# The final part of an input check goes from ScalarE to VectorE, and the verdict ahead of the last sum

**Profile.** The page is one execution under the profiler, slowest core; times in us unless marked ns, Lnnn a source line. Parts: engine busy times, 40 slices in busy tenths (PEclk is TensorE's granted clock), DMA queues, the critical chain, the costliest instruction groups (busy, mean ns, idle before and its releaser), DMA issues. The chain is left out here.

```text
span 209.6 us, 3520 instructions
## 1 busy us (share of the span) xinstructions
PE 157.7 (75%) x1484; PEld 141.6 (68%) x1484; DVE 138.5 (66%) x198; ACT 20.4 (10%) x38; POOL 13.2 (6%) x29
## 2 busy tenths in 40 slices
PE   0795595799999394987949195864939587599973
PEld 0485594699999383876939185754938477499972
DVE  2611189999999591937649192765829285599994
ACT  2060287200000000000000000000000000000043
POOL 6000000000110101010010101010110500000000
PEclk9996589699999878596999979997996969789999
DMA  7999999999999999999999999999999898999991
GB/s 209 275 288 263 247 203 231 207 210 224 207 230 207 230 203 234 195 242 195 231 203 234 199 219 219 215 224 207 231 199 238 191 246 191 209 215 207 212 239 35
DMA packets 4070, 45.42 MB, mean 217 GB/s; under 512 B 608, under 2 KB 992, under 8 KB 1888
## 3 DMA queue, kind: packets, MB, share of 16 engines
q0 software_dynamic: 3344, 41.95, 94.2%
q1 hardware_dynamic: 720, 3.39, 4.3%
HBM read 86.76 MB, written 0.52 MB: 416 GB/s over the span
## 5 line engine op out<-in xcount | busy, mean ns | idle before, releaser
L402 DVE TENSOR_TENSOR seen<-seen,ring 128x2560 uint32<-128x2560 uint32 x30 | 84.7, 2822 | 43.6 <-DMA ring<-x_stream 43.1
L489 PE MATMUL acts<-w_parts,ring 128*128 128x193 bf16 x1008 | 94.6, 255 | 1.8 <-SPq L200 1.7
L489 PEld LDWEIGHTS acts<-w_parts,ring 128*128 128x128 bf16 x1008 | 90.8, 101 | 3.5 <-SPq L200 2.3
L489 PE MATMUL dirgen<-w_parts,ring 128*128 128x193 bf16 (+1 forms) x304 | 41.1, 292 | 36.9 <-DMA ring<-x_stream 20.2
L489 PEld LDWEIGHTS dirgen<-w_parts,ring 128*128 128x128 bf16 (+1 forms) x304 | 31.1, 113 | 45.9 <-DMA ring<-x_stream 21.2
L291 ACT ACTIVATE junk<-ring,minus_one 128x1536 bf16<-128x1536 uint16 (+1 forms) x2 | 2.3, 1148 | 163.1 <-DMA ring<-x_stream 163.1
L226 POOL DMA_DIRECT2D ring<-x_stream x14 | 7.6, 546 | 132.0 <-DVE seen L402 84.9
L519 PE MATMUL acts<-lin_block,w 128*128 128x128 f32 x26 | 5.2, 352 | 4.5 <-DMA w<-w_pairs 4.5
L364 DVE TENSOR_REDUCE sums_dg<-dirgen 128x128 f32<-128x384 f32 x16 | 8.6, 537 | 0.0
L351 DVE TENSOR_TENSOR w_rest<-acts,w_parts 128x512 f32<-128x512 f32 (+1 forms) x4 | 2.4, 592 | 9.1 <-ACT w_parts L278 8.8
L519 PEld LDWEIGHTS acts<-lin_block,w 128*128 128x128 f32 x26 | 4.7, 264 | 4.7 <-DMA w<-w_pairs 4.7
(11 more groups left out here) (58 smaller groups left out, 69.5 us busy)
## 6 DMA issues: line engine op xcount, KB each, us to landing
ring<-x_stream POOLq DMA_DIRECT2D x14, 2560.0 KB, 38.6
ring<-x_stream POOLq DMA_DIRECT2D x2, 1280.0 KB, 38.0
w<-w_pairs SPq DMA_DIRECT2D x1, 2048.0 KB, 21.3
ring<-x_stream POOLq DMA_DIRECT2D x2, 640.0 KB, 34.8
ring<-x_stream POOLq DMA_DIRECT2D x2, 384.0 KB, 35.7
w<-w_pairs SPq DMA_DIRECT2D x1, 576.0 KB, 3.7
out<-out_sb SPq DMA_DIRECT2D x1, 480.0 KB, 6.0
ring<-x_stream POOLq DMA_DIRECT2D x1, 256.0 KB, 37.6
```

Source lines behind the costliest of these rows:

```text
L402: nc.vector.tensor_tensor(seen[:, :], seen[:, :], ring[:, n % RING, :].bitcast(U32), ALU.bitwise_or).then_inc(checked, 1)
L489: return nc.tensor.matmul(region[:, t, 0:MOVING], entries, w_parts[rows, slot, 0:MOVING], start=start, stop=False, skip_group_check=True)
```

**Timings so far.**

- median of 3 runs: 211.52 us
- profiled execution, its own time: 211.41 us
- its span in the profile: 209.6 us
- mean granted TensorE clock: 0.892
- PE, DVE, ACT busy: 157.7, 138.5, 20.4 us
- DMA share of the chain that ended last: 38%
- last store, 32 KB: issue to landing: 1.5 us

**Reference program.**

```python
def _multihot_emb(idx_int, W):
    x = idx_int.astype(jnp.float32)
    emb = jnp.einsum('bv,ev->be', x, W)
    return emb / jnp.sum(x, axis=1, keepdims=True)
rate_emb = emb_rate[rate_idx]                       # 6 rates
genre_emb = _multihot_emb(genre_idx, W_genre)       # 2048 x 25, entries 0 or 1
director_emb = _multihot_emb(director_idx, W_director)   # 2048 x 2186
actors_emb = _multihot_emb(actors_idx, W_actor)          # 2048 x 8030
feats = jnp.concatenate((rate_emb, genre_emb, director_emb, actors_emb), axis=1)
return jnp.einsum('bf,ef->be', feats, W_lin) + b_lin     # 64 columns
```

**Change tried.** The OR of the last part into the gathered words is dropped. VectorE subtracts the bits of 1.0 from the last part's 16-bit words itself and takes the maximum with zero, in one instruction with a running maximum into a fifth column of `worst`; TensorE adds five columns instead of four. ScalarE looks at the gathered words (parts 1 and 2) before part 3, where part 3 came first. The verdict is written between the last block's sums of parts and its merge into `out_sb`, where it came after the merge.

```diff
-        worst = sb("worst", [P, 4], F32)
+        worst = sb("worst", [P, 5], F32)
+        over = sb("over", [P, (LAST_PARTS[-1][1] - LAST_PARTS[-1][0]) * P], BF16)
...
+            act.wait_ge(parts_step, 4)
+            look(2, seen[:, FOLD:2 * FOLD].bitcast(U16))
             act.wait_ge(last_landed[3], 16)
-            look(2, part_bits(3))
-            act.wait_ge(parts_step, 5)
-            look(3, seen[:, FOLD:2 * FOLD].bitcast(U16))
+            look(3, part_bits(3))
...
-            def add_act(q):
+            def verdict_between():
+                dve.wait_ge(verdict_mm, 1)
+                nc.vector.tensor_scalar(wide[:, :], spare[0][0:1, 0, 0:1], 0.0, None, ALU.is_gt).then_inc(verdict, 1)
+
+            def add_act(q, between=None):
                 dve.wait_ge(act_mm, q + 1)
                 if q:
                     dve.wait_ge(act_merged, ACT_AHEAD + q)
                 summed_up(acts[q % 2], slice(0, 1), inv_act[:, :], sums_act[:, :, :], act_inverted, act_summed)
+                if between:
+                    between()
                 dve.wait_ge(act_inverted, q + 1)
...
             dve.wait_ge(last_landed[4], 16 * ROUNDS)
-            dve.wait_ge(parts_step, 4)
-            nc.vector.tensor_tensor(gathered, gathered, words(4, 0), ALU.bitwise_or).then_inc(parts_step, 1)
-            add_act(NB - 1)
-            dve.wait_ge(verdict_mm, 1)
-            nc.vector.tensor_scalar(wide[:, :], spare[0][0:1, 0, 0:1], 0.0, None, ALU.is_gt).then_inc(verdict, 1)
-
+            nc.vector.tensor_scalar(over[:, :], ring[:, RING - 1, LAST_PARTS[4][0] * P:].bitcast(U16), float(ONE_BITS), 0.0,
+                                    ALU.subtract, ALU.max, accum_out=worst[:, 4:5]).then_inc(part_excess, 1)
+            add_act(NB - 1, verdict_between)
...
-            for i in range(4):
-                pe.wait_ge(excess, i + 1)
-                last = nc.tensor.matmul(spare[0][0:1, 0, 0:1], worst[:, i:i + 1], ones_f[:, :], start=i == 0, stop=i == 3)
+            for i in range(5):
+                if i < 4:
+                    pe.wait_ge(excess, i + 1)
+                else:
+                    pe.wait_ge(part_excess, 1)
+                last = nc.tensor.matmul(spare[0][0:1, 0, 0:1], worst[:, i:i + 1], ones_f[:, :], start=i == 0, stop=i == 4)
             last.then_inc(verdict_mm, 1)
```

More of the change, by code:

```diff
@@ L162, in rec_head @@
         excess, verdict_mm, verdict = sem("excess"), sem("verdict_mm"), sem("verdict")
+        part_excess = sem("last_part_excess")
         wide_landed, wide_conv, wide_used = sem("wide_landed"), sem("wide_converted"), sem("wide_used")
```

**Estimate beforehand.** Input stream bounds the kernel until the final chunks land; only the 3.5 us behind can move. Verdict's tail -0.2 us against store's +0.35 gives about +0.15 us net: 211.65 us, between 211.1 and 212.3.

**Effect.** Run time stayed within half a per cent, up by 0.19%.

The changed kernel took 211.89 us (median, 211.73 to 213.04) beside 211.50 us of the kernel before (211.39 to 212.42). The ratio is 1.0019, 95% interval 1.0010 to 1.0028, so the change costs 0.39 us by the medians (0.2 to 0.6 us by the interval). It lies in the range of the prediction and on its side, but 0.24 us above its likeliest time.

The account below looks back on a forecast made before the run.

Parts of the forecast that it names:

- its side: Whole kernel: slower, by about +0.15 us net.
- its likeliest time: Whole kernel: 211.65 us.
- its opening words: Start of the forecast: input stream binds the kernel up to its last quarter of a microsecond.
- the tails are nearly level: Kernel's end: verdict's tail and last store's tail nearly level, the verdict's about 0.2 us longer.
- the danger that it might take 1.5 us: VectorE's running maximum on 512 elements: 1.5 us delays both tails over 1 us, to about 212.7; slower by over 0.5%: 0.06.
- the net sum: Kernel's end: -0.2 us from the verdict's tail against +0.35 us from the store's, about +0.15 us.
- SyncE's last wait: Kernel's end: after 0.4 us for the store, SyncE waits 0.2 us for TensorE, which reads the verdict too.

Follow-up runs that it names:

- before, later verdict: Kernel before with one more, unused OR of 128x512 words on VectorE between the last merge and the verdict; 211.83 us beside 211.49, ratio 1.0015.

**Why the prediction was right on the side and short on the size.**

**The main cause.** The changed kernel is slower because VectorE's last merge, and with it the last store, now waits for the verdict: VectorE has its sums and stands idle for 0.38 us, the store is issued 1.89 us after the final part lands instead of 1.46, and the end moves with it. With the merge alone put back ahead of the verdict the kernel took 211.49 us, the same as the kernel before beside it; with the order alone changed in the kernel before it took 212.10 us.

**What held.** The prediction said that only the 3.5 us behind the landing of the last input could move (its opening words, a quarter of a microsecond, do not fit that figure; the trace has 3.5). From the landing to the end of the span the five kernels show this (us; time after the landing in the second and third column):

| kernel | verdict written | store issued | landing to end of span | end of span less verdict / less store issue | median |
|---|---|---|---|---|---|
| before | 1.70 | 1.46 | 3.5 | 1.8 / 2.0 | 211.50, 211.49 beside the last three |
| changed | 1.56 | 1.89 | 3.9 | 2.3 / 2.0 | 211.89 |
| changed, merge first | 1.55 | 1.50 | 3.5 | 1.9 / 2.0 | 211.49 |
| before, verdict first | 1.70 | 2.04 | 4.0 | 2.3 / 2.0 | 212.10 |
| before, later verdict | 2.03 | 1.46 | 3.8 | 1.8 / 2.3 | 211.83 |

The end is the later of two tails: 2.0 us behind the issue of the last store, as the two kernels with a late store show, or 1.8 us behind the verdict, as the kernel with a later verdict shows. In the kernel before both give the same end: the store was issued at 207.59 us and the verdict written at 207.83, and the span ended at 209.6. That the tails are nearly level is what the prediction said, and delaying the verdict alone fits it: 0.33 us of delay, 0.34 us of time. The direction of both moves held too. The verdict was to come 0.2 us earlier and came 0.14 us earlier; the store was to come 0.3 to 0.4 us later and came 0.43 us later. The instruction with the running maximum was put at 0.4 to 0.9 us and took 0.69; the danger that it might take 1.5 us did not come up, and it hid behind ScalarE's look, which ended only at 207.39.

**What came out by luck.** For the verdict the prediction had ScalarE look at the third part first and at the gathered words after it, and said that the OR and one look leave the verdict's chain. The change does the reverse order, and a whole look still stands on that chain. Both looks cover 512 elements and take 0.72 us, so the swap cost nothing. What the change saved is the wait for the OR: ScalarE's last look began 0.26 us after the landing instead of 0.46, and from there to the verdict it took 0.06 us longer, with TensorE's last records at 0.24 us instead of 0.19 for the fifth column.

**What failed.** One step: the net sum took 0.2 us off the store's delay because the verdict's tail was held to be 0.2 us the longer one, by SyncE's last wait, of 0.2 us, which the view puts down to TensorE. That wait is no lead of the verdict. It is 0.2 us in the kernel before and in the three kernels where the verdict was early or the store late, whether the store was issued 0.24 us before the verdict was written or 0.34 us after it. It grew, to 0.6 us, only where the verdict was delayed.

The records of line 66, the closing of the program, show what it is. There each engine reports that it is done (a DRAIN that raises a semaphore), GpSimd (POOLq) waits for all the reports, and then it lets all engines go. The last two times of a row are the starts of its first and last record. Before the change:

```profile
L66 POOLq EVENT_SEMAPHORE  x2: 17/17/17, 209.4 to 209.5; - x2
...
L66 PEldq DRAIN  x1: 8/8/8, 209.0 to 209.0; - x1
L66 DVEq DRAIN  x1: 62/62/62, 209.3 to 209.3; - x1
L66 SPq DRAIN  x1: 7/7/7, 209.4 to 209.4; - x1
```

After it:

```profile
L66 PEldq DRAIN  x1: 8/8/8, 209.0 to 209.0; - x1
L66 DVEq DRAIN  x1: 61/61/61, 209.4 to 209.4; - x1
L66 SPq DRAIN  x1: 7/7/7, 210.0 to 210.0; - x1
```

And in the kernel before with a later verdict:

```profile
L66 PEldq DRAIN  x1: 8/8/8, 209.5 to 209.5; - x1
L66 SPq DRAIN  x1: 7/7/7, 209.5 to 209.5; - x1
L66 DVEq DRAIN  x1: 61/61/61, 209.8 to 209.8; - x1
```

TensorE (PEldq) is last in none of them. In the changed kernel it had reported 0.9 us ahead of SyncE, which still waited 0.2 us: in all five kernels 0.2 us pass from the last report to the end of the span, whoever was last. The verdict's tail ends on VectorE (DVEq), which reads back the verdict that it wrote and reports 1.58 to 1.59 us after writing it in all five kernels; SyncE reports 1.78 to 1.80 us after it issued the last store. In the kernel before, the two reports end, to the hundredth, at 209.41 and 209.39 us. So the store had 0.02 us of slack and not 0.2: instead of +0.15 us its delay counts almost in full, +0.43 us by the trace and +0.39 us by the medians. The verdict's 0.14 us take nothing further off: they are already in the 0.43 us, as the store waits for the verdict, and with two level tails only the one that becomes longer counts.

**What the traces alone could mislead to.** The spans of the two profiled executions differ by 0.6 us, of which 0.18 us is the landing itself (206.13 against 206.31). This is scatter of single executions, not the change: the changed kernel with its merge put back shows 206.12, and the kernel before with a later verdict, which changes nothing ahead of that point, 206.30. The view of the chain that ended last is no help here. Before, it ended at the verdict; after, it ends at the merge, and its DMA share went from 38% to nothing:

```profile
DVE 3%; ACT 1%; issue 0%; PE 0%; ACTq 0%; DVEq 0%
```

It is followed back from the last recorded instruction of a compute engine, and neither the store's landing nor the engines' reports at the closing are among these. By the Trainium skill (Perfetto Trace Analysis, "Summary: the profiler window per engine type") the record of such a DMA leaves out its data movement. The trace agrees: the last store's record is 0.34 us long, while the issue to the landing takes 1.5 us.

**What to carry to other kernels.**

At the end of a kernel list every tail, from its last instruction to the end of the span, and count what an instruction does to each. An instruction that waits should not stand, in an engine's order, ahead of one that releases the last store: here that order alone cost 0.61 us. Where two tails are level, shortening one is worth nothing (here the verdict 0.15 us earlier, with the store left where it was, gave 211.49 us beside 211.49), and delaying either costs the whole delay. A short wait at the closing of a kernel, and the engine that a view names for it, did not show here who was late. Read when each engine reports at the closing, and compare two kernels, before such a wait enters a sum.

**What the runs showed of the hardware that was not expected.**

The running maximum costs as much per 16-bit element as an OR per 32-bit word: 512 elements of uint16 from SBUF took 0.69 us, and the OR of 512 words in the kernel with the later verdict 0.68 us. The Trainium skill (VectorE: DVE Perf Modes, "The perf-mode tier table") has a plain `tensor_scalar` on bf16 in SBUF at four times the base rate; this trace, where the form with the accumulated output on uint16 is recorded as an operation of its own (TENSOR_SCALAR_CACHE_REDUCE), shows no such gain. Its accumulator is read by a further instruction of 0.08 us on VectorE, where ScalarE's read took 0.19 us.

Reading back a flag and branching on it is a long tail for one number: after the verdict was written, TensorE needed 1.18 to 1.21 us to its report at the closing and VectorE, the engine that wrote it, 1.58 to 1.59 us. Its load alone was 0.54 us on VectorE. What VectorE does longer than TensorE was not looked into.
